# A sparse graph attention layer on one core: attention starts at step 5, step 6 attends two tiles, and the last steps are written out

**Profiler page.** How to read it: one execution, slowest core, us unless ns; L and a number is a source line. 1 busy time by engine, 2 the same in 40 slices (tenths; PEclk the granted TensorE clock), 3 DMA queues, 4 the chain that set the end, 5 groups by cost and what they waited for, 6 DMA issues and landing times.

```text
span 761.2 us, 12836 instructions
## 1 busy us (share of the span) xinstructions
PE 561.0 (74%) x2756; PEld 369.0 (48%) x2757; DVE 678.3 (89%) x2804; ACT 546.3 (72%) x663; POOL 472.1 (62%) x397
## 2 busy tenths in 40 slices
PE   1886678776887777787687777877787768767765
PEld 1762345543555555554454453554454445444444
DVE  8957699989999999989889989898989989988983
ACT  2857677778677887778877777778777877887810
POOL 3002677777777777766766666666656765666662
PEclk9996698889888888878879889879887887888987
DMA  8999899999999999999999999999999999999931
GB/s 316 427 419 425 354 408 415 412 413 416 415 413 415 414 416 412 414 413 416 415 414 415 416 415 415 413 416 416 415 414 415 416 414 415 416 414 415 391 95 26
DMA packets 53315, 299.09 MB, mean 393 GB/s; under 512 B 11071, under 2 KB 12735, under 8 KB 20530
## 3 DMA queue, kind: packets, MB, share of 16 engines
q1 hardware_dynamic: 41010, 281.36, 90.1%
q0 software_dynamic: 12288, 17.55, 6.5%
HBM read 298.78 MB, written 8.52 MB: 404 GB/s over the span
## 4 chain that ended last, share of the span: by engine, by line
DMA 55%; DVE 17%; PE 10%; issue 8%; POOL 6%; ACT 3%; POOLq 0%; SPq 0%; DVEq 0%; ACTq 0%
DMA adj_ring<-in_adj_dram 45%; DMA near_all<-table,edge_index 7%; POOL near_all L511 6%; DVE edge L750 4%; PE summed L1303 3%; PE words L1264 3%; DMA table<-near_all 2%; DVE found L792 2%; ACT edge L557 2%; DVE stats L708 2%; PE words L1253 1%; DVE work L739 1%; DMA x_all<-in_x_dram 1%; PE words L1226 1%; DVE work L949 1%
## 5 line engine op out<-in xcount | busy, mean ns | idle before, releaser
L511 POOL DMA_INDIRECT near_all<-table,index x320 | 400.1, 1250 | 254.4 <-issue 223.6
L1264 PE MATMUL words<-edge,eye_bits 128*128 128x512 bf16 x1024 | 274.2, 407 | 0.0
L557 ACT ACTIVATE edge<-adj_ring 128x2048 bf16<-128x2048 f32 x124 | 236.4, 1906 | 31.7 <-DMA adj_ring<-in_adj_dram 27.1
L563 ACT ACTIVATE edge<-edge 128x2048 bf16<-128x2048 bf16 x124 | 236.9, 1910 | 3.9
L750 DVE TENSOR_SCALAR edge<-adj_ring 128x2048 bf16<-128x2048 f32 x132 | 163.6, 1241 | 23.0 <-DMA adj_ring<-in_adj_dram 21.2
L1264 PEld LDWEIGHTS words<-edge,eye_bits 128*128 128x128 bf16 x1024 | 101.3, 113 | 131.6 <-issue 52.4
L1287 PE MATMUL small<-child_more,work 128*128 128x44 f32 x128 | 29.0, 318 | 160.5 <-DVE work L883 160.5
L1303 PE MATMUL summed<-work,eye 128*128 128x128 f32 x640 | 125.6, 369 | 1.0 <-DVE work L953 1.0
L1303 PEld LDWEIGHTS summed<-work,eye 128*128 128x128 f32 x640 | 117.2, 277 | 1.2 <-DVE work L953 1.2
L1287 PEld LDWEIGHTS small<-child_more,work 128*128 128x128 f32 x128 | 22.5, 221 | 164.7 <-DVE child_more L877 164.7
L792 DVE MAX8 found<-words 128x8 int32<-128x256 f32 x256 | 90.9, 417 | 4.8 <-PE words L1264 4.6
(11 more groups left out here) (104 smaller groups left out, 780.2 us busy)
## 6 DMA issues: line engine op xcount, KB each, us to landing
adj_ring<-in_adj_dram SPq DMA_DIRECT2D x256, 1024.0 KB, 17.7
near_all<-table,index POOLq DMA_INDIRECT x320, 5.7
table<-near_all SPq DMA_DIRECT2D x4, 1056.0 KB, 11.8
x_all<-in_x_dram SPq DMA_DIRECT2D x4, 1024.0 KB, 10.9
out_dram<-x_all SPq DMA_DIRECT2D x3, 1024.0 KB, 18.1
near_all<-table,edge_index POOLq DMA_INDIRECT x64, 5.5
out_dram<-x_all SPq DMA_DIRECT2D x1, 512.0 KB, 23.1
out_dram<-x_all SPq DMA_DIRECT2D x1, 256.0 KB, 2.2
```

The lines of the kernel that those rows point to most:

```text
L511: pool.indirect_dma_start(near[k][:, s, :], None, table, bass.IndirectOffsetOnAxis(ap=index[k][:, s:s + 1].bitcast(U32), axis=0), bounds_c ...
L557: nc.scalar.activation(edge[b][:, q * CHUNK:(q + 1) * CHUNK], adj_ring[:, b * CHUNKS + q, :], ACT.Sign) \
L563: nc.scalar.activation(edge[b][:, q * CHUNK:(q + 1) * CHUNK], edge[b][:, q * CHUNK:(q + 1) * CHUNK], ACT.Relu).then_inc(edges_by_scalar, 1)
L1264: done = nc.tensor.matmul(words[b][:, h * BANK:(h + 1) * BANK], eye_bits[:, c, :], edge[b][:, at:at + BANK], start=False, stop=(c == BITS ...
```

**Starting point.**

- median of 3 runs: 762.37 us (762.05 to 764.35)
- the profiled execution: 763.06 us, its span 761.2 us
- busy share of the span: DVE 89%, PE 74%, ACT 72%, POOL 62%
- HBM: 404 GB/s over the span
- chain that ended last: DMA 55%, DVE 17%, PE 10%, issue 8%, POOL 6%, ACT 3%
- DMA, mean GB/s in the 40 slices: 316 427 419 425 354 408 415 412 ... 415 391 95 26

**Computes.**

```python
h = jnp.maximum(_layernorm(x, axis=-1), 0.0)          # x is 8192 x 128
wh = jnp.matmul(h, weight).reshape(n, H, OUT_PER_HEAD) # H = 4 heads of 32
logit_parent = jnp.einsum('nhf,hf->nh', wh, a_src)
logit_child = jnp.einsum('nhf,hf->nh', wh, a_dst)
e = jax.nn.leaky_relu(logit_parent[:, None, :] + logit_child[None, :, :], 0.2)
att = jax.nn.softmax(jnp.where(adj[..., None] > 0, e, -9e15), axis=1)
return x + jnp.einsum('njh,jhf->nhf', att, wh).reshape(n, -1)
```

**Change tried.** Attention starts at step 5 in place of 4 (tile 0). Step 6 attends tile 1 by itself and then tile 2, interleaved with its search as before; from step 7 on all is as it was. Steps 60 to 63 leave the loop, and what follows step 63 is written out: the second of VectorE's conversions of tile 63 comes after the index of tile 62; the searches of tiles 62 and 63 lead, with the attention of tile 60 between them; tiles 61 and 62 are attended together, then tile 63. Products of tile 63's own rows are made ahead of the work on its returned shares, and TensorE adds them under a signal of their own. SyncE reads the flag before the last store in place of after it.

```diff
+    FIRST_STEP = 5
+    DOUBLE_STEPS = (6,)
+    AT_STEP = {5: 0, 6: 2, 7: 3}
...
+        def attends(i, r):
+            t, k, n = at(i, r, ATTENDED)
+            if isinstance(i, int) and LISTS * i + r < FIRST_STEP:
+                return -1, k, n
+            if isinstance(i, int) and LISTS * i + r < 2 * LISTS:
+                t = AT_STEP[LISTS * i + r]
+                return t, t % LISTS, t // LISTS
+            return t, k, n
...
             for last in PARCELS:
+                if last == TILES:
+                    sp.wait_ge(flags_made, 2)
+                    some = sp.value_load(any_flag[0:1, 0:1], min_val=0, max_val=P)
                 sp.wait_ge(out_staged, last)
...
             def step(i, r):     # ScalarE
+                if catches_up(i, r):
+                    exponentials(attended - 1, 1 - ak % 2)
+                    keep_out(kept - 1, 1 - sk % 2)
...
+            def attend_alone(t, k):     # VectorE
+                b = k % 2
+                spread_child_out(t, k, t // LISTS)
+                make_to_row(t, k)
+                add_logits(t, k, t // LISTS)
+                add_more_logits(t, b)
+                leak_logits(t, b)
+                mask_logits(t, k)
+                find_max(t, b)
+                shift_logits(t, b)
+                sum_exps(t, b)
+                invert_sums(t, b)
+                make_shares(t, b)
+                pick_shares(t, k)
+                sum_edge_share(t, b)
+                multiply_own(t, k)
+                multiply_edge(t, k)
...
                 if taking:
                     take_surplus(taken_of, tk)
+                    if catches_up(i, r):
+                        make_edge_index(taken_of, tk)
+                        attend_alone(attended - 1, (ak - 1) % LISTS)
...
-                if converting:
+                if converting and not is_last(t):
                     convert(t, b, 2 * n + k // 2, VECTOR_CHUNKS[1:])
...
+            find_words(y, 0)            # VectorE after step 63; u, v, y, z = 60..63
+            take_surplus(v, slots(v))
+            find_codes(y, 0)
...
+            make_index(y, slots(y))
+            convert(z, 1, 2 * (z // LISTS) + 1, VECTOR_CHUNKS[1:])
+            carry_more(y, 0, slots(y))
...
+            find_words(z, 1)
+            shift_logits(u, 0)
+            find_codes(z, 1)
...
+            make_index(z, slots(z))
...
+            for t in (v, y):
+                add_more_logits(t, t % 2, y)
+            for t in (v, y):
+                leak_logits(t, t % 2, y)
...
+            make_shares(z, 1)
+            multiply_own(z, slots(z)).then_inc(last_own_made, 1)
...
+            pick_shares(z, slots(z))
...
             sum_edge_share(z, 1)
-            multiply(z, slots(z))
+            multiply_edge(z, slots(z))
...
             def step(i, r):     # TensorE
+                if catches_up(i, r):
+                    return_child(attended - 1, (ak - 1) % LISTS)
+                    add_up(added - 1, (dk - 1) % LISTS)
+                    send_shares(attended - 1, (ak - 1) % LISTS)
```

More of the change, by code:

```diff
@@ L50, in gat_kernel @@
     SUMMED = 5
-    KEPT = 5
+    FIRST_STEP = 5
+    DOUBLE_STEPS = (6,)
+    AT_STEP = {5: 0, 6: 2, 7: 3}
     PIECES = 4
@@ L300, in gat_kernel @@
         product_made = sem("product_made")
+        last_own_made = sem("last_own_made")
         tile_summed = sem("tile_summed")
@@ L349, in at, with catches_up, follows @@
             return LISTS * i + r - lag, (r - lag) % LISTS, i + (r - lag) // LISTS
+        def catches_up(i, r):
+            return isinstance(i, int) and LISTS * i + r in DOUBLE_STEPS
+        def attends(i, r):
[6 more added lines that the diff above has]
+            return t, k, n
+        def follows(i, r):
+            t, k, n = at(i, r, SUMMED)
+            if isinstance(i, int) and LISTS * i + r <= FIRST_STEP:
+                return -1, k, n
+            if isinstance(i, int) and LISTS * i + r < 2 * LISTS:
+                t = AT_STEP[LISTS * i + r] - 1
+                return t, t % LISTS, t // LISTS
+            return t, k, n
         def is_early(t):
@@ L369, in wait_edges, with is_last @@
                 wait(eng, edges_by_scalar, by_scalar(t, q))
+        def is_last(t):
+            return isinstance(t, int) and t == TILES - 1
         def is_tile(t):
@@ L378, in every_step @@
                     step(i, r)
-            with eng.Fori(2, TILES // LISTS) as i:
+            with eng.Fori(2, TILES // LISTS - 1) as i:
                 for r in range(LISTS):
                     step(i, r)
-            for r in range(LISTED):
-                step(TILES // LISTS, r)
+            for r in range(LISTS):
+                step(TILES // LISTS - 1, r)
         def projected(u):
@@ L440, in _ @@
                 first = last
-            sp.wait_ge(flags_made, 2)
-            some = sp.value_load(any_flag[0:1, 0:1], min_val=0, max_val=P)
             blocks = sp.alloc_register("blocks_asked")
@@ L448, in _ @@
             sp.reg_mov(redone, 0)
-            sp.wait_ge(out_sent, 16 * len(PARCELS))
             with sp.If(some > 0):
+                sp.wait_ge(out_sent, 16 * len(PARCELS))
                 sp.dma_start(mean_all[:], table[MEAN_ROW, :].partition_broadcast(P)).then_inc(mean_landed, 16)
@@ L624, in step @@
                 now, nk, n = at(i, r)
-                attended, ak, _ = at(i, r, ATTENDED)
+                attended, ak, _ = attends(i, r)
                 listed, fk, _ = at(i, r, LISTED)
-                kept, sk, _ = at(i, r, KEPT)
+                kept, sk, _ = follows(i, r)
+                if catches_up(i, r):
+                    exponentials(attended - 1, 1 - ak % 2)
+                    keep_out(kept - 1, 1 - sk % 2)
                 converting = is_tile(now) and not (isinstance(now, int) and now < 2)
@@ L643, in _ @@
             every_step(act, step)
[L645 to L649, removed]
+            u, v, y, z = range(TILES - 4, TILES)
+            keep_begin(y, 0)
+            keep_record(y, y % LISTS)
+            keep_ends(y, 0)
+            exponentials(u, 0)
+            keep_out(u - 1, 1)
+            keep_begin(z, 1)
+            keep_record(z, z % LISTS)
+            keep_ends(z, 1)
+            exponentials(v, 1)
+            exponentials(y, 0)
+            keep_out(u, 0)
+            keep_out(v, 1)
+            exponentials(z, 1)
+            keep_out(y, 0)
+            keep_out(z, 1)
             act.wait_ge(flags_made, 2)
@@ L943, in sum_edge_share, with multiply_own @@
                 nc.vector.tensor_reduce(share_edge[b][:], share_more[b][:], AX_X, ALU.add).then_inc(edge_share_made, 1)
-            def multiply(t, k):
+            def multiply_own(t, k):
                 b = k % 2
@@ L948, in multiply, with multiply_edge @@
                 wait(dve, tile_summed, t - 1)
-                nc.vector.tensor_tensor(product[b][:, 0:OWN, :].rearrange("p s (h f) -> p s h f", h=H),
-                                        near[k][:, 0:OWN, 0:D].rearrange("p s (h f) -> p s h f", h=H),
-                                        share[b][:, 0:OWN, :].unsqueeze(3).to_broadcast([P, OWN, H, DH]), ALU.mult)
+                return nc.vector.tensor_tensor(product[b][:, 0:OWN, :].rearrange("p s (h f) -> p s h f", h=H),
+                                               near[k][:, 0:OWN, 0:D].rearrange("p s (h f) -> p s h f", h=H),
+                                               share[b][:, 0:OWN, :].unsqueeze(3).to_broadcast([P, OWN, H, DH]),
+                                               ALU.mult)
+            def multiply_edge(t, k):
+                b = k % 2
                 dve.wait_ge(edge_share_made, t + 1)
@@ L956, in multiply @@
                     .then_inc(product_made, 1)
+            def attend_alone(t, k):
+                b = k % 2
+                spread_child_out(t, k, t // LISTS)
[13 more added lines that the diff above has]
+                multiply_edge(t, k)
             def step(i, r):
@@ L963, in step @@
                 taken_of, tk, _ = at(i, r, TAKING)
-                attended, ak, before = at(i, r, ATTENDED)
+                attended, ak, before = attends(i, r)
                 b, fb = k % 2, fk % 2
@@ L969, in step @@
                     take_surplus(taken_of, tk)
+                    if catches_up(i, r):
+                        make_edge_index(taken_of, tk)
+                        attend_alone(attended - 1, (ak - 1) % LISTS)
                 if attending:
                     spread_child_out(attended, ak, before)
-                if taking:
+                if taking and not catches_up(i, r):
                     make_edge_index(taken_of, tk)
@@ L1025, in step @@
                     sum_edge_share(attended, ak % 2)
-                if converting:
+                if converting and not is_last(t):
                     convert(t, b, 2 * n + k // 2, VECTOR_CHUNKS[1:])
                 if attending:
-                    multiply(attended, ak)
+                    multiply_own(attended, ak)
```

(139 more changed lines are left out.)

**Forecast.** The prediction took the load of the adjacency matrix, at about 415 GB/s, to bound the kernel almost to the end. From 762.4 us it took 2 for the start and 4 for the tail: 756.4 us, range 753.6 to 759.8.

**Effect.** The kernel now needs 0.58% less time.

The changed kernel takes 758.25 us (median of 4 runs, 757.94 to 758.95) against 763.26 us (4 runs) for the kernel before: ratio 0.9942, interval 0.9929 to 0.9956. The prediction was 756.4 us with a range of 753.6 to 759.8.

The account below looks back on a forecast made before the run.

Parts of the forecast that it names:

- 2 from the start: Steps 4 to 6: with no attention in step 4 the wait goes; 2 us of the 2.5 us lost transfer counted as kept.
- 4 from the end: Tail behind the loads: earlier last searches and own products run while the shares travel, together about 4 us.
- the flag, counted as nothing: End of the kernel: the flag read, like the written-out steps, was counted as no gain.
- By then the loads should have more lead than that needs: Step 6: a tile attended alone takes about 5.8 us, and the loads' lead should exceed that.
- so about 2.5 us of transfer is lost: Some ten microseconds after step 4's wait: two 2 us slices at 179 and 139 GB/s cost about 2.5 us of transfer.
- The search and the gathers: Tail: GpSimd waits for tile 63's index; with both searches earlier, the last index was estimated 3.3 us sooner.
- a little of which: Part of the last index's 3.3 us, unsized, that goes to finishing tiles 61 and 62 before tile 63.
- the moved conversion lets both searches begin earlier: Tail: with the conversion at 721.92 no longer ahead of tile 62's search, the searches of tiles 62 and 63 begin earlier.
- The last tile: Very end: own products (0.69 us) and their sums (1.38 us) run while the shares travel, saving about 1.3 us.

**Why the prediction was right in its total and wrong in one of its terms.**

The forecast was 6 us faster, 2 from the start and 4 from the end; measured were 4.4 us by the ratio, and with the new end alone the kernel was 4.6 us faster. The main cause of the gain is the order of the last two searches: with the search of tile 63 no longer behind the attention of tile 60, GpSimd has the index of tile 63 before it has finished the gathers of tile 62, and does not wait for it. With the old order put back (and with it the old place of the last conversion and TensorE's order of two steps) the kernel took 762.42 us against 762.67 for the kernel before (ratio 0.9998), GpSimd paused again ahead of tiles 62 and 63 (1.93 and 2.96 us), and its last gather left at 746.92 us in place of 744.00. In the five profiles with the new order the last gather left between 743.26 and 744.42 us, in the three with the old order between 745.16 and 746.92. How much of the 4.4 us this order is worth is less sure: the run without it loses 4.3, but its profile shows 2.9 at the last gather.

That the time fell inside the stated range is in part luck. Of the forecast 6 us, 2 did not come; and of the 4 from the end, the forecast terms brought 3.2 by the profiles (2.3 and 0.9), the flag, counted as nothing, 0.8 more.

**The start: 2 us forecast, none measured.** The prediction read a hole in the rate of the transfers near 90 us, 2.5 us of transfer lost behind VectorE's wait of 5.00 us for the first edge rows, and counted 2 of these as kept once attention began a step later. With the new start alone the kernel took 763.03 us against 762.88 (ratio 0.9995, interval 0.9986 to 1.0005, so at most 1.1 us). Two steps of the argument failed.

First, "By then the loads should have more lead than that needs". Step 4 became 4.67 us shorter and step 6, with two tiles, 4.91 us longer, and the hole came back at 110 us: with the new start alone it lacked 2.8 us of transfer, against 2.7 before. In the table below, with one execution of each kernel, the size of the hole goes not with the start but roughly with the moment at which the first stage is over: it lacked 2.7 and 2.8 us where VectorE began step 3 at 67.6 us, and nothing where it began at 65.4 and 66.3, and up to step 3 all these kernels do the same. Why is not shown.

Second, and deeper, "so about 2.5 us of transfer is lost". That was worked out from the mean rate, and a load has landed only when the last of its sixteen parts has. These are the first and the last completion signal of the last load, beside the beginning of step 3 and the hole between 60 and 140 us (the transfer that its slices lack against 415 GB/s), in one execution each:

```
kernel                                   step 3 us   hole us   first part us   last part us
before                                   67.59       2.7       710.4           721.9
new start alone                          67.60       2.8       711.6           721.1
own products put back                    67.18       1.8       709.9           721.4
after                                    66.67       1.4       709.2           721.8
order of the searches put back           67.30       1.2       709.7           721.4
new end alone                            66.62       0.7       708.6           721.1
flag read after the last store           66.26       0         708.6           721.5
conversion put back                      65.36       0         708.2           721.5
```

With no hole the first part lands two to three us earlier; the last part lands from 721.1 to 721.9 us whatever the hole. Parts that run ahead lose their lead in a hole, and the slowest part, which the conversions wait for, is not late for it. The completion signals around the hole of the kernel before show it: of two loads in a row the first parts landed 6.1 us apart (88.4 and 94.5), the last parts 2.8 us (92.7 and 95.5). From the forty-first load to the last one a last part landed every 2.72 us on average in all eight executions, with a hole or without. The distance between first and last part grows over the run: before, 2.7 us at tile 9, 6.9 at tile 31, 11.5 at tile 63. By these figures even a start without any hole would have brought nothing at the last load; no run was built that removes the hole and leaves all else, so this is read from the traces and not from times.

The Trainium skill, page "DMA: Bandwidth & Descriptors", section "Why a DMA increments its semaphore by 16 and not by 1", says that a transfer runs on up to sixteen engines which finish independently, and that only the full sixteen mean that the data is there; the traces agree, with sixteen signals for the last load and 9.5 to 13.3 us between the first and the last of them. The same page, section "Latency and other measured facts", says that two of the sixteen are usually slower than the rest, and calls its explanation a guess; the records here don't name the engine of a part, so no run shows which ones lag.

**The search and the gathers: the wait right, its reason in part, its size a little too large.** Forecast was the last index 3.3 us sooner, "a little of which" going to tiles 61 and 62; with the 1.3 us of the last tile taken off, the 4 us of the end leave 2.7 for this. The index came 3.8 us sooner, the last gather left 2.7 us sooner, and VectorE began on the last edge rows 2.3 us sooner. What took the difference was GpSimd, not VectorE's work on tiles 61 and 62: the index waited from 735.31 to 736.48 for it. The prediction's reason, that the moved conversion lets both searches begin earlier, holds for tile 62 alone: with the conversion put back its search began later (723.85 us against 722.12), that of tile 63 earlier (729.84 against 730.32), and the kernel took 759.31 us. With the whole order put back the search of tile 63 began at 734.54 and the kernel took 762.42 us. What brings that search forward is its place ahead of the rest of tile 60's attention.

**The last tile: about right.** Forecast were 1.3 us from own products that run while the shares travel. From the last edge rows to the copied sum the profile shows 0.9 us less. With these products put back the kernel took 759.38 us, 1.5 us more than the changed kernel by the ratios, whose intervals overlap. In profiles with TensorE at the granted clock 1.00 from the last edge rows to the copied sum, that stretch took 7.29 us with the products put back and 6.21 and 6.22 us with them ahead: 1.1 us.

**The flag: counted as nothing, worth about 0.8 us.** From the copied last sum to the end of the span it was 4.4 us and is 3.6. With the flag read behind the issue of the last store and the branch behind its landing, as before, the changed kernel took 760.35 us, and that stretch was 5.0 us.

**What to carry to other kernels.**

A dip in the mean rate of the transfers need not be time lost: here it took the lead of the parts that ran ahead and left the slowest one where it was. Look at when the last part of a load lands, over several executions, before paying anything for a smoother rate. At the end of a pipeline, ask which engine carries the longest row of indivisible work (here GpSimd's eighteen gathers at 1.3 to 1.4 us each) and order the others so that it does not wait. A flag that is known early can be read before the last store, so that the branch on it runs while the store lands (here 0.8 us); the branch ahead of the store was not tried. And compare the last microseconds of two profiles only with TensorE's granted clock beside them: ten sums of the last tile took 1.38 us at 1.00 and 2.50 us at 0.50.

**What the runs showed of the hardware that was not expected.**

With the conversion put back, the sixteen parts of the last load of 1 MB landed 13.3 us apart (708.2 to 721.5 us), with the mean rate at 412 to 417 GB/s nearly all the way, and the distance had grown from about 2 us at tile 3. SyncE's branch past the code for flagged tiles was followed by its next instruction only 2.5 to 2.8 us later in all eight kernels (758.51 to 760.96 us before the change), whether the last store had landed or not. And the eight executions differ by 2.2 us in where the pipeline stands after its first stage (step 3 began between 65.36 and 67.60 us), while the last loads land within 0.8 us.
